# Gated delta attention and a mixture of experts on one core: no opening block, new orders in the groups, and the second pair's outer products beside level 0

## The chip, the cores and the metric

One core of a Trainium2 chip runs the whole program: TensorE (PE, with its weight loads PEld), VectorE (DVE), ScalarE (ACT), GpSimd (POOL) and SyncE (SP, which issues the loads and stores here). The metric is the time of one execution in microseconds, as a median over runs; lower is better.

## The reference, cut to what matters

The input is 8 sequences of 1024 tokens with 128 features, 16 groups of 512 tokens in all. The attention part computes for each of 8 heads (64 wide) a state that decays by a gate at each token:

```python
q, k, v = heads(xn @ Wq), heads(xn @ Wk), heads(xn @ Wv)
alpha = sigmoid(heads(xn @ Wa + ba))
k = k / maximum(norm(k), NORM_EPS)
def step(S, inp):
    q_t, k_t, v_t, a_t = inp
    S = a_t[..., None] * S + k_t[..., None] * v_t[..., None, :]
    return S, einsum('bhji,bhj->bhi', S, q_t)
out = outs @ Wo + residual
...
x = x + layernorm(attention(layernorm(x)))
x = x + layernorm(experts(layernorm(x)))     # top 2 of 8 experts, plus a shared one
```

## The kernel before

The attention part works on 16 groups (`g`) of 512 tokens, in one instruction stream for each engine, written out by hand and tied by counting semaphores. Nothing schedules it: an engine does its instructions in the order in which the program emits them, and waits where a count is short.

A group has two halves, `c` = 0 and 1, one for each two of the four head pairs (`n` = 0 to 3). Each half goes through seven levels `l` = 0 to 6 (runs of 1, 2, 4 up to 64 tokens). At a level TensorE multiplies keys and queries within runs into a PSUM tile L (`level`), VectorE multiplies keys and queries by products of gates (`update`, line 922), and masked copies (`merge`, lines 936 and 945) put the result of levels 0 to 4 into the attention tile AC. ScalarE copies AC into AT (`spread`) and the results of levels 5 and 6 straight from L (`place`, line 790). A half-level later may start only when these have run.

Beside the levels stands other work of the group, of the one before it and of the next, in a table of items, `BESIDE[c, l]`: `k`, `q`, `a`, `v` (projections of keys, queries, gates, values; three matmuls each, for a high and a low part), `s` (squares of keys summed for each head), `r` (keys transposed, which ScalarE copies to KTOK), `w` (attention within a tile), `kv` (outer products of keys and values for each tile of 128 tokens), `f` (attention from states), `o` (output projection), `t` and `x` (transposes of the next input, and of the input to the experts), `l` (routing logits). In an item the second number is the group, relative to `g`. A name like k3 or r1 below is an item with its `n`.

All items but `w`, `f` and `o` take turns on two PSUM banks, PJ0 and PJ1. So each waits for the reader of the item two before it: ScalarE (`take`) for `k`, `q`, `a`, `r`, `t`, `x`, `l`; VectorE for `s` (`key_squares`), `v` (`scale_values`) and `kv` (`states`, lines 977 and 979).

GpSimd does in each group, in this order: norms of the first keys (`key_norms`, line 878), the roots for the next input's normalisation, products of gates over runs (`gate_products`, line 872), norms of the other keys, products of queries and gates (`one_run`, line 859), the input's remainder, and the same start for the next group.

Ahead of all that stands a block of its own, which loads the weights, normalises and transposes group 0's input and splits input and weights into two parts. A block ends for every engine when the last has ended, SyncE with its loads among them. After the attention part come blocks for the experts, which the change doesn't touch.

Of the kernel before, what the change touches and what calls it, by code (L numbers as in the profile page):

```python
# [18 lines left out]
F32 = mybir.dt.float32  # L19
# [8 lines left out]
P = 128  # L28
# [29 lines left out]
LOADED = 7 + 2 * NP_  # L58
# [3 lines left out]
class AttentionSems:  # L62


    def __init__(self, sem):
# [43 lines left out]
                    self.exp_done, self.routed]  # L109

# [116 lines left out]
def build(nc, x, Wq, Wk, Wv, Wa, ba, Wo, gamma, beta, gate_w, w_gate, w_up, w_down, sw_gate, sw_up, sw_down,  # L227
# [4 lines left out]
    with top:  # L232
# [41 lines left out]
        load_w, load_c, load_sel = sem("load_w"), sem("load_c"), sem("load_sel")  # L274
# [97 lines left out]
        with att:  # L372
# [19 lines left out]
            NBA = sbuf(att, "NBA", [P, 4, NT])  # L392
            STA = sbuf(att, "STA", [P, 3, NT, 6])
# [81 lines left out]
            A = [AttentionSems(lambda name: sem(f"a{i}_{name}")) for i in range(2)]  # L475

            with nc.Block() as block:  # L477
                s = A[0]

                @block.sync  # L480
                def _(sp):
                    sp.dma_start(X[:, 0:NT, :], x_g[:, 0, :, :]).then_inc(load_first, 16)
                    for i, w in enumerate((Wq, Wk, Wv, Wa)):
                        sp.dma_start(RAW[:, i, :], w).then_inc(load_w, 16)
                    sp.dma_start(ident[:, :], c_ident).then_inc(load_c, 16)
                    with nc.allow_non_contiguous_dma(reason="small vectors put on partitions"):
                        sp.dma_start(BA[:, :], ba.rearrange("(n p) -> p n", p=P)).then_inc(load_c, 16)
                        sp.dma_start(GB[:, 0:1], gamma.rearrange("(p o) -> p o", o=1)).then_inc(load_c, 16)
                        sp.dma_start(GB[:, 1:2], beta.rearrange("(p o) -> p o", o=1)).then_inc(load_c, 16)
                        sp.dma_start(GW[:, :], gate_w.rearrange("e d -> d e")).then_inc(load_c, 16)  # L490
                    sp.dma_start(MASK[:, :], c_masks).then_inc(load_c, 16)
                    sp.dma_start(SELH[:, :], c_heads).then_inc(load_c, 16)
                    for j in range(NP_):
                        for half, head in enumerate(HEADS_OUT[j]):
                            sp.dma_start(WO[half * DH:(half + 1) * DH, j, :], Wo[head * DH:(head + 1) * DH, :]).then_inc(load_c, 16)
                    sp.dma_start(X[:, NT:, :].rearrange("p (g t) d -> p g t d", t=NT), x_g[:, 1:, :, :]).then_inc(load_rest, 16)
                    for i, (we, ws) in enumerate(((w_gate, sw_gate), (w_up, sw_up))):
                        sp.dma_start(GUR[:, i, 0:EF].rearrange("p (e f) -> p e f", f=F), we.rearrange("e d f -> d e f")).then_inc(load_ffn, 16)
                        sp.dma_start(GUR[:, i, EF:], ws).then_inc(load_ffn, 16)
                    sp.dma_start(RANK[:, :], c_rank).then_inc(load_ffn, 16)  # L500
                    sp.dma_start(WD[:, 0:FT, :], w_down.rearrange("e f d -> (e f) d").rearrange("(p t) d -> p t d", t=FT)).then_inc(load_ffn, 16)
                    sp.dma_start(WD[:, FT:FT + 2, :], sw_down[0:2 * P, :].rearrange("(t p) d -> p t d", p=P)).then_inc(load_ffn, 16)
                    sp.dma_start(WD[0:SF - 2 * P, FT + 2, :], sw_down[2 * P:SF, :]).then_inc(load_ffn, 16)
                    sp.wait_ge(load_c, LOADED * 16)

                @block.gpsimd
                def _(pool):
                    link = Link(pool, s.plink)
                    link(nc.gpsimd.memset(HALF[:, :], -0.5))
                    roots(pool, link, COMING, s.in_stat, 1, s.in_root)  # L510
                    nc.gpsimd.memset(AT[:, :, :, :, :], 0.0)
                    nc.gpsimd.memset(AC[:, :, :, :, :], 0.0)
                    pool.wait_ge(s.act_evac, 1)
                    nc.gpsimd.tensor_tensor(WL[:, 0:2, :], RAW[:, 0:2, :], WH[:, 0:2, :].bitcast(F32), ALU.subtract)
                    input_remainder(pool, s, 0, 1)

                @block.scalar
                def _(act):
                    act.wait_ge(load_w, 4 * 16)
                    nc.scalar.activation(WH[:, :, :], RAW, ACT.Copy).then_inc(s.act_evac, 1)  # L520
                    act.wait_ge(s.in_root, 1)
                    apply(TWICE, lambda t: group_tile(0, t), lambda t: XHAT[:, t, :]).then_inc(s.xhat_ready, 1)
                    apply(PLAIN[COMING], lambda t: group_tile(0, t), lambda t: X1[:, 0, t, :])
                    act.wait_ge(s.proj_done, 1)
                    take_input(act, s, OB[1][:, :], 0, 1)

                @block.tensor
                def _(pe):
                    pe.wait_ge(load_c, LOADED * 16)
                    pe.wait_ge(s.xhat_ready, 1)  # L530
                    for t in range(NT):
                        last = nc.tensor.transpose(OB[1][:, t * P:(t + 1) * P], XHAT[:, t, :], ident[:, :])
                    last.then_inc(s.proj_done, 1)

                @block.vector
                def _(v):
                    link = Link(v, s.link)
                    v.wait_ge(load_first, 16)
                    statistics(link, COMING, lambda t: group_tile(0, t), s.in_stat)
                    v.wait_ge(s.act_evac, 1)  # L540
                    nc.vector.tensor_tensor(WL[:, 2:4, :], RAW[:, 2:4, :], WH[:, 2:4, :].bitcast(F32), ALU.subtract)

            BESIDE = {(0, 0): [("r", -1, 2), ("r", -1, 3), ("w", -1, 2)],
                      (0, 1): [("k", 0, 2), ("w", -1, 3), ("kv", -1, 1)],
                      (0, 2): [("k", 0, 3), ("q", 0, 2)],
                      (0, 3): [("s", 0, 2), ("q", 0, 3)],
                      (0, 4): [("f", -1, 1), ("s", 0, 3), ("v", 0, 0), ("x", -2, 0)],  # L550
# [10 lines left out]
            LEADING = [(kind, 0, n) for kind, n in (("k", 0), ("a", 0), ("k", 1), ("q", 0), ("s", 0), ("q", 1), ("s", 1), ("a", 1), ("a", 2), ("a", 3))]  # L561
# [3 lines left out]
            plan = {(g, c, l): [(kind, g + later, n) for kind, later, n in BESIDE[c, l] if 0 <= g + later < NG] for g, c, l in STEPS}  # L565
# [19 lines left out]
            tile_of = lambda g: lambda t: group_tile(g % NG, t)  # L585

            with nc.Block() as block:
                s = A[1]

                @block.tensor  # L590
                def _(pe):
# [14 lines left out]
                    def project(it):  # L606
# [10 lines left out]
                        elif kind == "v":  # L617
                            toks = slice(n * P, (n + 1) * P)
                            last = split3(bank[:, :], XH[:, g % 2, toks], XL[:, g % 2, toks], WH[:, 2, :], WL[:, 2, :])
# [8 lines left out]
                        elif kind == "l":  # L628
                            pe.wait_ge(s.act_evac, nth_taken["x", g, 0])
                            for t in range(NT):  # L630
                                last = nc.tensor.matmul(bank[:, t * E:(t + 1) * E], XT2[:, t * P:(t + 1) * P], GW[:, :], start=True, stop=True)
# [86 lines left out]
                    def beside(it):  # L718
                        kind, g, n = it
                        if kind == "w":  # L720
                            within_tiles(g, n)
                        elif kind == "f":
                            from_states(g, n)
                        elif kind == "o":
                            if n == 0:
                                pe.wait_ge(s.ot_ready, half(g, 1) + 1)
                            output_tiles(s, OB[0], range(2 * n, 2 * n + 2))
                        else:
                            project(it)

                    for it in LEADING:
                        project(it)
# [9 lines left out]
                def _(act):  # L742
                    def take(it):
# [15 lines left out]
                        elif kind == "q":  # L759
                            if g:  # L760
                                act.wait_ge(s.q_one, (g - 1) * NP_ + n + 1)
                                act.wait_ge(s.lv_done, lv(g - 1, n // 2, 1, n % 2))
                            last = nc.scalar.activation(raw_queries(n), bank[:, :].rearrange("p (m s two) -> p m s two", two=2, s=2), ACT.Copy)  # L763
# [43 lines left out]

                    for it in LEADING:
                        take(it)
                    for g, c, l in STEPS:  # L810
                        if (c, l) == (0, BLOCKS):
                            spread(g, c)
                        if l == NL - 1:
                            place(g, c, BLOCKS)
                        for it in plan[g, c, l]:
# [5 lines left out]
                        if l == NL - 1:  # L821
                            place(g, c, l)
# [27 lines left out]
                def _(pool):  # L850
# [34 lines left out]

                    first_half(0)
# [586 lines left out]
```

## Time and profile before

| what | us |
|---|---|
| median of 3 runs | 1418.78 (1414.47 to 1424.3) |
| the profiled execution | 1415.12 |
| its span, first to last instruction | 1413.3 |
| TensorE busy in the span | 1291.6 |
| VectorE, GpSimd, ScalarE busy | 1022.1, 847.4, 818.2 |

The rows come from one profiled execution; 1.8 us of its time lie outside the span. Starts are counted from the span's start. In a row of the timeline the bracket tells how long the engine had been idle and what released it. Matmuls overlap, so their busy time is not time at their peak.

### The profile page before, as it was taken

The numbers are of one execution on the slowest core, as the hardware profiler recorded it, in microseconds if no ns is written. First come the engines' busy times: TensorE is split into PE (matmuls) and PEld (weight loads), VectorE is DVE, ScalarE is ACT, GpSimd is POOL, SyncE is SP. The second block draws the span as 40 slices with busy tenths as digits, with TensorE's granted clock in tenths as the row PEclk, the third lists the DMA queues.
The fourth block names the chain that finished last, engine by engine and source line by source line (L and its number), as shares of the span: only waits on it lengthen the run. The fifth ranks groups of instructions, "written<-read, shape, count | busy, mean of one in ns | idle before, by whom it ended". The sixth has DMA issues, their size and how long they took to land. (4 is left out here: it accounts for less than half of the span.)

```text
span 1413.3 us, 49286 instructions
## 1 busy us (share of the span) xinstructions
PE 1291.6 (91%) x20656; PEld 1028.8 (73%) x20656; DVE 1022.1 (72%) x2161; ACT 818.2 (58%) x1512; POOL 847.4 (60%) x934
## 2 busy tenths in 40 slices
PE   1899999999999999999999967799999999999997
PEld 0688777877877787777778755567777777777775
DVE  0698879788887978988888968666665656555564
ACT  2456566566656566565656553456566666665564
POOL 2655575566457556645755635367666767676675
PEclk9899999999999999999999978999999999999998
DMA  8000000000000000000000000000000000000000
GB/s 221 20 4 3 3 3 3 4 3 3 3 4 3 3 3 3 3 3 3 3 4 3 4 2 1 0 9 8 8 8 8 7 7 7 7 15 7 7 8 16
DMA packets 17687, 15.56 MB, mean 11 GB/s; under 512 B 2784, under 2 KB 14928, under 8 KB 17488
## 3 DMA queue, kind: packets, MB, share of 16 engines
q1 hardware_dynamic: 17488, 12.65, 3.2%
q8 instruction: 156, 2.56, 0.8%
q14 instruction: 43, 0.35, 0.1%
HBM read 8.45 MB, written 4.19 MB: 9 GB/s over the span
## 5 line engine op out<-in xcount | busy, mean ns | idle before, releaser
L1316 POOL TENSOR_TENSOR HGL<-HG,HGH 128x512 fp32r<-128x512 f32 x224 | 289.8, 1298 | 175.9 <-ACT HGH L1261 173.6
L922 DVE TENSOR_TENSOR Z<-Z,TT 128x512 f32<-128x512 f32 x384 | 286.6, 786 | 79.1 <-PE L L679 58.6
L1352 DVE TENSOR_TENSOR TU<-SG,U 128x512 f32<-128x512 f32 x176 | 119.8, 681 | 146.6 <-PE U L292 81.3
L1268 ACT ACTIVATE SG<-G 128x512 f32<-128x512 f32 x224 | 133.1, 594 | 116.9 <-PE G L292 116.9
L1261 ACT ACTIVATE HGH<-HG 128x512 fp32r<-128x512 f32 x224 | 140.8, 629 | 60.8 <-DVE HG L1356 56.6
L859 POOL TENSOR_TENSOR Z<-Z,AL 128x512 f32<-128x512 f32 x64 | 88.7, 1396 | 65.2 <-ACT Z L763 34.2
L757 ACT ACTIVATE Z<-PJ 128x512 f32<-128x512 f32 x64 | 38.4, 600 | 150.6 <-PE PJ L292 150.6
L1356 DVE TENSOR_TENSOR HG<-TU,C 128x512 f32<-128x512 f32 x176 | 120.9, 687 | 6.1
L290 PE MATMUL PJ<-XH,WL 128*128 128x512 f32 x192 | 94.7, 493 | 32.6 <-PEq L477 17.0
L676 PEld LDWEIGHTS L<-Z 64*64 64x64 f32 x6144 | 100.4, 136 | 28.7 <-issue 15.6
L421 POOL TENSOR_SCALAR VAR<-MVA 128x4 f32<-128x4 f32 x47 | 25.2, 535 | 153.4 <-DVE MVA L409 151.2
L676 PE MATMUL L<-Z 64*64 64x32 f32 x6144 | 111.3, 222 | 2.7 <-DVE Z L922 2.7
L945 DVE COPY_PREDICATED AC<-MASK,L 128x512 f32<-128x512 uint32 x128 | 110.1, 860 | 1.1
L290 PE MATMUL G<-XH,GUL 128*128 128x512 f32 x224 | 95.5, 426 | 7.7 <-PEq L1186 4.0
L1215 PE MATMUL Y<-HGH,WDL 128*128 128x512 f32 x224 | 93.9, 419 | 8.1 <-POOL HGL L1316 7.3
L290 PE MATMUL U<-XH,GUL 128*128 128x512 f32 x224 | 91.3, 408 | 9.6 <-DVE TU L1352 9.5
L872 POOL TENSOR_TENSOR TT<-TT 128x256 f32<-128x256 f32 (+2 forms) x192 | 86.0, 448 | 15.0
L878 POOL TENSOR_TENSOR RN<-N,HALF 128x16 f32<-128x16 f32 x32 | 94.2, 2943 | 0.8 <-DVE N L951 0.7
L291 PE MATMUL U<-XL,GUH 128*128 128x512 f32 x224 | 89.8, 401 | 0.0
L291 PE MATMUL G<-XL,GUH 128*128 128x512 f32 x224 | 89.2, 398 | 0.0
L292 PE MATMUL G<-XH,GUH 128*128 128x512 f32 x224 | 89.0, 397 | 0.0
L292 PE MATMUL U<-XH,GUH 128*128 128x512 f32 x224 | 89.0, 397 | 0.0
(187 smaller groups left out, 3178.4 us busy)
## 6 DMA issues: line engine op xcount, KB each, us to landing
out<-X SPq DMA_DIRECT2D x16, 256.0 KB, 2.3
GUR<-in_L_ffn_w_gate SPq DMA_DIRECT2D x1, 704.0 KB, 17.8
GUR<-in_L_ffn_w_up SPq DMA_DIRECT2D x1, 704.0 KB, 7.0
WD<-in_L_ffn_w_down SPq DMA_DIRECT2D x1, 704.0 KB, 6.6
X<-in_L_attn_x SPq DMA_DIRECT2D x1, 256.0 KB, 3.1
Z<-in_L_attn_Wq SPq DMA_DIRECT2D x1, 256.0 KB, 3.3
Z<-in_L_attn_Wk SPq DMA_DIRECT2D x1, 256.0 KB, 3.9
Z<-in_L_attn_Wv SPq DMA_DIRECT2D x1, 256.0 KB, 4.2
```

The lines of the kernel that those rows point to most:

```text
L290: nc.tensor.matmul(out, wl, xh, start=True, stop=False)
L291: nc.tensor.matmul(out, wh, xl, start=False, stop=False)
L292: return nc.tensor.matmul(out, wh, xh, start=False, stop=True)
L676: last = nc.tensor.matmul(out, keys(p, h, cols), seconds, start=True, stop=True)
L878: nc.gpsimd.tensor_tensor(RN[:, c, :, :].rearrange("p t h -> p (t h)"), N2[:, c, :, :].rearrange("p t h -> p (t h)"), HALF[:, 0:NT * 4], A ...
L922: nc.vector.tensor_tensor(z, z, run, ALU.mult).then_inc(s.up, 1)
L945: nc.vector.copy_predicated(out, mask, got).then_inc(s.merged, 1)
L1261: nc.scalar.activation(HGH[0:rows, n % RING, :], HG[0:rows, n % RING, :], ACT.Copy).then_inc(s.hgh_done, 1)
L1268: nc.scalar.activation(SG[0:rows, n % 2, :], G[n % 2][0:rows, :], ACT.Silu).then_inc(s.silu_done, 1)
L1316: nc.gpsimd.tensor_tensor(HGL[0:rows, n % RING, :], HG[0:rows, n % RING, :], HGH[0:rows, n % RING, :].bitcast(F32), ALU.subtract).then_inc ...
L1352: nc.vector.tensor_tensor(TU[:, n % 2, :], SG[:, n % 2, :], U[n % 2][:, :], ALU.mult).then_inc(s.tu_done, 1)
L1356: nc.vector.tensor_tensor(HG[:, n % RING, :], TU[:, n % 2, :], C[j][:, :], ALU.mult).then_inc(s.hg_done, 1)
```

## The change

The opening block is gone. Its work stands at the head of the same streams, with a semaphore for each load (`opening_loads`, `opening_act` and so on), in another order of loads and with the weights split one matrix at a time. The input's remainder moves from GpSimd to VectorE, and the second group's statistics, the plain copy of tile 0 and the masks' wait are placed behind it. Eight projections instead of ten come before level 0; two gates go beside levels 0 and 1 (`FOLLOWING`).

In the groups, `kv` of the second pair moves from level 1 to level 0; `s` of pairs 2 and 3 one level earlier, with VectorE's reading of them behind the masked copy of levels 2 and 3; `states` between the two masked copies of level 1; and the placing of level 6 ahead of that level's items on ScalarE.

```diff
-            BESIDE = {(0, 0): [("r", -1, 2), ("r", -1, 3), ("w", -1, 2)],
-                      (0, 1): [("k", 0, 2), ("w", -1, 3), ("kv", -1, 1)],
-                      (0, 2): [("k", 0, 3), ("q", 0, 2)],
-                      (0, 3): [("s", 0, 2), ("q", 0, 3)],
-                      (0, 4): [("f", -1, 1), ("s", 0, 3), ("v", 0, 0), ("x", -2, 0)],
+            BESIDE = {(0, 0): [("r", -1, 2), ("r", -1, 3), ("w", -1, 2), ("kv", -1, 1)],
+                      (0, 1): [("k", 0, 2), ("w", -1, 3)],
...
-            LEADING = [(kind, 0, n) for kind, n in (("k", 0), ("a", 0), ("k", 1), ("q", 0), ("s", 0), ("q", 1), ("s", 1), ("a", 1), ("a", 2), ("a", 3))]
+            LEADING = [(kind, 0, n) for kind, n in (("k", 0), ("a", 0), ("q", 0), ("k", 1), ("q", 1), ("s", 0), ("a", 1), ("s", 1))]
+            FOLLOWING = {(0, 0, 0): [("a", 0, 2)], (0, 0, 1): [("a", 0, 3)]}
...
+            def opening_pool(pool):
+                link = Link(pool, first.plink)
+                nc.gpsimd.memset(HALF[:, :], -0.5).then_inc(first.half_ready, 1)
+                nc.gpsimd.memset(AT[:, :, :, :, :], 0.0).then_inc(first.cleared, 1)
+                nc.gpsimd.memset(AC[:, :, :, :, :], 0.0).then_inc(first.cleared, 1)
+                pool.wait_ge(first.half_ready, 1)
+                roots(pool, link, COMING, first.in_stat, 1, first.in_root)
+
+            def opening_act(act):
+                def high(n):
+                    i = HIGH_ORDER[n]
+                    act.wait_ge(load_weight[i], 16)
+                    nc.scalar.activation(WH[:, i, :], RAW[:, i, :], ACT.Copy).then_inc(first.w_high, 1)
+
+                act.wait_ge(first.half_ready, 1)
+                nc.scalar.activation(WARM[:, :], HALF[:, 0:1], ACT.Sigmoid)
+                for n in range(3):
+                    high(n)
+                act.wait_ge(first.in_root, 1)
+                apply(TWICE, lambda t: group_tile(0, t), lambda t: XHAT[:, t, :]).then_inc(first.xhat_ready, 1)
+                high(3)
...
+            def opening_tensor(pe):
+                pe.wait_ge(load_ident, 16)
+                pe.wait_ge(first.xhat_ready, 1)
...
+                pe.wait_ge(first.xl_ready, 1)
+                pe.wait_ge(first.w_low, 3)
+                pe.wait_ge(load_small, 32)
+
+            def opening_vector(v):
...
+                v.wait_ge(load_first, 16)
+                statistics(link, COMING, lambda t: group_tile(0, t), first.in_stat)
+                for n in range(3):
+                    low(n)
+                v.wait_ge(first.xh_ready, 1)
+                nc.vector.tensor_tensor(XL[:, 0, :], XTMP[:, :], XH[:, 0, :].bitcast(F32), ALU.subtract).then_inc(first.xl_ready, 1)
+                low(3)
+                v.wait_ge(load_next, 16)
+                statistics(link, COMING, tile_of(1), s.in_stat)
...
                         if l == NL - 1:
                             place(g, c, BLOCKS)
+                            place(g, c, l)
                         for it in plan[g, c, l]:
...
-                        if l == NL - 1:
-                            place(g, c, l)
...
+                        if l == 1 and half(g, c):
+                            merge(g, c, l, lambda: states(g - 1 + c, 1 - c))
+                        elif l < BLOCKS:
                             merge(g, c, l)
+                        if c == 0 and l in (2, 3):
+                            key_squares(g, l)
```

How the instructions stand at three places, before first and then after.

The start on TensorE, with what each row waits for. Before:

```order
L532 MATMUL OB<-ident,XHAT 128x128 [waits a0_xhat_ready,load_c]
L532 MATMUL OB<-ident,XHAT 128x128 x3
L477 UNCONDITIONAL_BRANCH
L590 UNCONDITIONAL_BRANCH [waits barrier_Pool_Activation_PE_DVE_SP_release]
L290 MATMUL PJ<-XH,WL 128x512
```

After:

```order
L607 MATMUL OB<-ident,XHAT 128x128 [waits first_xhat_ready,load_ident]
L607 MATMUL OB<-ident,XHAT 128x128 x3
L308 MATMUL PJ<-XH,WL 128x512 [waits load_small,first_w_low,first_xl_ready]
L309 MATMUL PJ<-XL,WH 128x512
L310 MATMUL PJ<-XH,WH 128x512
```

The block's end between the transposes and the first projection is gone; the projection waits for its own operands.

The end of half c=0 on ScalarE: AT is placed from L, first level 5 (two rows of 32), then level 6 (64); XTMP and XH are the next input, KTOK the copies of keys. Before:

```order
L790 ACTIVATE AT<-L 32x16x32 x2
L434 ACTIVATE XTMP<-PJ,GB 128x512
L436 ACTIVATE XH<-XTMP 128x512
L790 ACTIVATE AT<-L 64x16x64
L779 ACTIVATE KTOK<-PJ 128x512 x2
```

After:

```order
L847 ACTIVATE AT<-L 32x16x32 x2
L847 ACTIVATE AT<-L 64x16x64
L453 ACTIVATE XTMP<-PJ,GB 128x512
L455 ACTIVATE XH<-XTMP 128x512
L836 ACTIVATE KTOK<-PJ 128x512 x2
```

Level 6's placing moved ahead of the input's two steps.

Levels 0 to 2 of half c=0 on TensorE, from w2 (OB, AT, V) on; the wide matmuls are k2 and k3, L with 64x2x32 is level 1, KTOK marks the outer products. Before:

```order
L698 MATMUL OB<-AT,V 64x128 x8
L672 MATMUL L<-Z 64x2x32 x32
L290 MATMUL PJ<-XH,WL 128x512
L291 MATMUL PJ<-XL,WH 128x512
L292 MATMUL PJ<-XH,WH 128x512
L698 MATMUL OB<-AT,V 64x128 x8
L642 MATMUL PJ<-V,KTOK 64x64 x16
L676 MATMUL L<-Z 64x32 x32
L290 MATMUL PJ<-XH,WL 128x512
```

After:

```order
L750 MATMUL OB<-AT,V 64x128 x8
L694 MATMUL PJ<-V,KTOK 64x64 x16
L724 MATMUL L<-Z 64x2x32 x32
L308 MATMUL PJ<-XH,WL 128x512
L309 MATMUL PJ<-XL,WH 128x512
L310 MATMUL PJ<-XH,WH 128x512
L750 MATMUL OB<-AT,V 64x128 x8
L728 MATMUL L<-Z 64x32 x32
L308 MATMUL PJ<-XH,WL 128x512
```

The outer products stand ahead of level 1 now. On VectorE, the states (S) that read them stand behind the two masked copies of level 1 before:

```order
L936 COPY_PREDICATED AC<-MASK,L 128x512
L945 COPY_PREDICATED AC<-MASK,L 128x256x2
L979 SCALAR_TENSOR_TENSOR S<-S,TT,PJ 128x64 x6
L922 TENSOR_TENSOR Z<-Z,TT 128x2x64x4 x2
L945 COPY_PREDICATED AC<-MASK,L 128x128x4
```

After:

```order
L995 COPY_PREDICATED AC<-MASK,L 128x512
L1040 SCALAR_TENSOR_TENSOR S<-S,TT,PJ 128x64 x6
L1006 COPY_PREDICATED AC<-MASK,L 128x256x2
L981 TENSOR_TENSOR Z<-Z,TT 128x2x64x4 x2
L1006 COPY_PREDICATED AC<-MASK,L 128x128x4
```

They moved between the copies.

## Rows read from the trace of the kernel before

**Rows 1.** Stretches: busy time of each engine (instructions), granted clock, DMA share, GB/s.
```profile
53.00:65.00 12.00, 12.00 (x212) 9.53 (x205) 6.87 (x13) 5.42 (x9) 10.71 (x13) 0.57 0.01 3
75.00:800.00 725.00, 691.27 (x16946) 570.69 (x16946) 608.30 (x1290) 435.98 (x788) 430.78 (x513) 1.00 0.01 3
434.20:454.20 20.00, 19.13 (x530) 16.22 (x530) 16.76 (x36) 12.54 (x24) 18.36 (x27) 1.00 0.02 5
```

**Rows 2.** The tile XHAT: durations in ns, first and last start in us.
```profile
L627 PE MATMUL PJ<-ident,XHAT x60: 271/272/328, 67.3 to 757.1; 128*128 128x128 f32 x60
```

**Rows 3.** Timeline of the start: start, us, engine, line, idle before.
```profile
7.60 1.91 ACT L520 ACTIVATE WH<-Z 128x2048 fp32r<-128x2048 f32 x1 [5.59 <-DMA Z<-in_L_attn_Wa]
...
7.96 0.20 POOL L424 TENSOR_TENSOR NBA<-NBA,RSA 128x8 f32<-128x8 f32 x1
...
8.11 1.80 POOL L511 MEMSET AT<- 128x2048 f32 x1
9.42 1.63 ACT L429 ACTIVATE XHAT<-X,NBA,RSA 128x128 f32<-128x128 f32 x4
...
14.39 11.78 SPq L498 DMA_DIRECT2D GUR<-in_L_ffn_w_gate  x1
...
14.56 1.11 PE L532 MATMUL OB<-ident,XHAT 128*128 128x128 f32 x4 [14.56 <-DMA WO<-in_L_attn_Wo]
15.71 0.78 ACT L434 ACTIVATE XTMP<-OB,GB 128x512 f32<-128x512 f32 x1 [3.12 <-PE OB L532]
...
17.22 1.26 POOL L440 TENSOR_TENSOR XL<-XTMP,XH 128x512 fp32r<-128x512 f32 x1 [4.11 <-ACT XH L436]
...
32.67 0.76 PE L290 MATMUL PJ<-XH,WL 128*128 128x512 f32 x1 [17.00 <-PEq L477]
```

**Rows 4.** Timeline of group 0, GpSimd.
```profile
42.74 1.29 POOL L859 TENSOR_TENSOR Z<-Z,AL 128x512 f32<-128x512 f32 x1 [2.32 <-ACT AL L769]
...
60.03 2.93 POOL L878 TENSOR_TENSOR RN<-N,HALF 128x16 f32<-128x16 f32 x1 [0.58 <-DVE N L951]
```

**Rows 5.** TensorE's waits in 12 groups (116.6 to 708 us): total, times, longest.
```profile
PE PJ L290 <- DVE S L979: 12.2, 12, 1.1
...
PE PJ L290 <- DVE V L962: 6.5, 12, 0.7
```

**Rows 6.** Timeline of group 8, values of half c=0.
```profile
454.24 0.69 DVE L962 TENSOR_TENSOR V<-PJ,RN 128x512 f32<-128x512 f32 x1 [0.58 <-POOL RN L878]
...
454.99 0.50 PE L290 MATMUL PJ<-WH,XL 128*128 128x512 f32 x1 [0.41 <-DVE V L962]
```

**Rows 7.** Timeline, keys transposed in half c=1, groups 8 and 15.
```profile
461.53 1.00 ACT L790 ACTIVATE AT<-L 64x1024 f32<-64x1024 f32 x1
461.56 0.48 PE L290 MATMUL PJ<-WH,XL 128*128 128x512 f32 x1
...
463.07 0.66 PE L650 MATMUL PJ<-ident,Z 128*128 128x128 f32 x4 [0.57 <-ACT KTOK L779]
...
809.15 0.47 PE L290 MATMUL PJ<-WH,XL 128*128 128x512 f32 x1
...
810.09 0.66 PE L650 MATMUL PJ<-ident,Z 128*128 128x128 f32 x4
```

**Rows 8.** Timeline of group 8, levels 1 and 2 of half c=0.
```profile
441.54 1.31 DVE L945 COPY_PREDICATED AC<-MASK,L 128x512 f32<-128x512 uint32 x1
...
443.57 0.59 ACT L758 ACTIVATE KSQ<-PJ 128x512 f32<-128x512 f32 x1
...
443.91 0.50 PE L290 MATMUL PJ<-XH,WL 128*128 128x512 f32 x1 [0.87 <-DVE S L979]
```

**Rows 9.** Timeline of group 8, half c=1.
```profile
469.73 0.97 PEld L631 LDWEIGHTS PJ<-GW,XT 128*128 128x128 f32 x8 [0.56 <-DVE S L979]
...
472.59 1.26 DVE L922 TENSOR_TENSOR Z<-Z,TT 128x512 f32<-128x512 f32 x2
...
477.82 3.27 DVE L922 TENSOR_TENSOR Z<-Z,TT 128x512 f32<-128x512 f32 x2 [0.79 <-PE L L679]
```

## What the change does to the time: a prediction

> **What bounds the kernel now.** I read the busy times of stretches of the span first, then the waits of TensorE in the middle of the attention part, then the timelines of the start, of group 0 and of one group (group 8, from 434 us). In 725 us of the attention part TensorE is busy 691.27 and VectorE, the next, 608.30 [rows 1]. The input transposes of the 15 groups 1 to 15 start between 67.3 and 757.1, so a group takes 49.3 us [rows 2], of which TensorE waits some 2.3. Time can come from two places only: a start in which TensorE does not work yet, and its waits in a group.
>
> The start is long. The first transposes run at 14.56, released by the last Wo load. The remainder of the input is ready at 18.48. Then TensorE sits until 32.67, released by the end of the block: SyncE is still issuing loads, one of them for 11.78 us [rows 3].
>
> In 12 groups TensorE waits 12.2 us for states (L979) and 6.5 for scaled values (L962) [rows 5]. These are not alike. The wait for values is the end of a GpSimd chain that hardly pauses: 18.36 of the 20 us from 434.2 to 454.2 are busy [rows 1], 27 instructions from the gate products to the key norms; VectorE's scaling waits for it 0.58, TensorE for that 0.41 [rows 6]. That chain begins when ScalarE has taken the gate a1. So a group has two halves: **from a1 to the second value projection** GpSimd sets the pace, and a TensorE wait removed there only makes the 0.41 longer; **from there to the next a1** TensorE sets it, and a removed wait counts in full.
>
> **The opening, term by term.** The block and its closing barrier go; each engine waits for just the load that it needs. What remains of the chain: the roots are done at 8.16. Then four normalised tiles, 1.63; they stood behind the 2048-wide copy of all weights, which ran from 7.60, when the fourth matrix had landed, to 9.51. The three copies that now come ahead need three of these matrices and a quarter each of its 1.91, so ScalarE is free for the tiles at about 8.2; they end at 9.85. The transposes take 1.11, to 11.0; affine step and rounding take the 1.5 from 15.71 to 17.22, to 12.5. The remainder moves from GpSimd (1.26) to VectorE, which does 512 columns of two operands in 0.63 [rows 9]; with latencies TensorE starts at 13.25 instead of 32.67: **19.4 us** [rows 3].
>
> What moves costs nothing as long as its cover holds. The clearing of AT (1.80) [rows 3] and of AC, half as wide, goes ahead of the roots, under GpSimd's wait for the statistics, which releases it only about 2.8 us before 8.16. ScalarE's table for the sigmoid now loads while ScalarE waits for weights. The second group's statistics, the mask load and the plain copy of tile 0 move behind the start and have until level 0, some 9 us later; without that cover they would cost 1.2 on VectorE and 1.6 on ScalarE. SyncE passes fewer issues before each load that is needed, and the foot-of-queue loads (11.78 us of issue) are needed by nobody before the last group.
>
> The projections ahead of level 0 go from ten to eight; gates 2 and 3 fill waits beside levels 0 and 1. Before, GpSimd began with the product behind a1 at 42.74, 10.1 us after TensorE's start [rows 4]. Without the table load on the way, and with q0 ahead of k1, I count 9.1. Group 0 goes through the GpSimd chain too, so this 0.95 counts, and the 0.58 that the last key norms waited at 60.03 [rows 4], as their squares come one level earlier: **1.5 us**. Opening in all 20.9. Bounds: 17, if a load gates the start some 4 us later, and 24, if group 0 also loses half of its stretch at the lower clock (53 to 65 us, granted 0.57) [rows 1].
>
> **The groups, term by term.** *The last level is placed ahead of the next input.* Before, ScalarE places (1.00 at 461.53) behind the input's two steps, the first key copy waits behind that, and TensorE behind the copy: v3 starts at 461.56, the second key transposes at 463.07, 1.51 apart. In the last group, which has no next input, the same pair starts at 809.15 and 810.09, 0.94 apart [rows 7]. The difference is 0.57, on the TensorE-paced half. The placing itself is hidden: ScalarE waits for the input's transposes at that point. I take 0.6 for 15 groups, **9.0 us**; bounds 0.3 and 0.75.
>
> *States between the two masked copies, half c=1.* The logits wait behind the states for their bank; their weights come 0.56 after the last ones where matmuls of that width follow each other 0.23 apart [rows 9], so 0.3 of it is a wait, in another group 0.2. States now run earlier by one masked copy (1.31) [rows 8], and the wait goes: 0.25 in 13 groups, **3.2 us**. VectorE is what is late next: its update at 472.59 hands level 4 a first half at 473.2 [rows 9], and TensorE, 0.85 earlier, would want it at about 473.4. It just fits.
>
> *Outer products beside level 0, states one masked copy earlier, squares one level earlier, half c=0.* This lies on the GpSimd-paced half. Before, q2 waits 0.87 for states [rows 8]. After, k3 takes that bank. Three delays are new: the placing (1.00) now stands ahead of gates 2 and 3, and the key transposes wait for their banks, about 0.4 by my count of ScalarE's queue (between 0 and 1.0); the states still end 0.3 to 0.6 after k3 could start, as level 1 is put off by the outer products; and q2 waits about 0.55 for ScalarE's two reads of k3 (0.59 each) [rows 8]. Counted through to the first value projection, TensorE arrives there within 0.1 us of before, and up to 0.41 would still vanish in the wait at 454.99. I take nothing; past that cover each 0.1 us costs 1.5 in all.
>
> **Sum.** 20.9 + 9.0 + 3.2 = 33.1. The profiled execution took 1415.1, which gives 1382.0; it lies 3.7 below the median of the runs shown, which gives 1385.7. I forecast **1384**.
>
> **Rivals.**
> *B, the groups give nothing.* The new waits of r2, k3 and q2 sum to 1.2 to 1.5 us where about 1.0 is removed. If they are 0.4 longer than that the cover is used up; at 1.2 longer the 12.2 us are gone: 1415.1 − 20.9 = 1394, or 1398 by the median. For it: three waits on two engines in a row. Against: the last of them has some 10 us to run out before the values.
> *C, the GpSimd chain itself changes length.* Two updates of VectorE take 1.26 us at 472.59 and 3.27 at 477.82, where GpSimd adds and multiplies beside them [rows 9]; one such meeting is worth 2 us, and VectorE's new order moves its updates against the chain. If it spares the chain, the wait of 0.41 shrinks as well: 15 × 0.4 = 6 more, 1378; if it adds as much, 1390. The page "SBUF — State Buffer" of the Trainium skill, section "SBUF: two separate sides", states that these two engines share one pair of ports as an exclusive lock, held for a whole instruction; by that rule the meetings, not the lengths of the queues, decide here, and the rows at 472.59 and 477.82 agree with it.
> *D, the start is not free.* Another load gates TensorE as the last Wo load did at 14.56: the start comes 5 us later, 1389.
> *E, slower.* TensorE's clock. From 53 to 65 us of group 0 the granted clock was 0.57, mostly the lower of its levels, while TensorE was busy for all 12 us [rows 1]. If the new waits at k3 and q2 bring that on in every group, 12 us at half rate hold up to 6 of loss: from 6 groups on the gain is gone, and all 15 give about 1470. Against: waits of the same size in groups 1 to 15 leave the clock at 1.00 [rows 1]. The Trainium skill's page "TensorE: Matmul & The Clock Gate", Part 1, says that an idle array falls to half rate until it has been busy again, which fits group 0.
>
> **Chances.** Forecast 0.56, B 0.16, C 0.16 (half each way), D 0.10, E 0.02. The range reaches from C's good side with the opening's 24 us (1371) to B by the median (1398). Only E, or B together with D, ends within 1% (14 us, about what a measurement of this kernel can tell) or above: faster 0.95, same 0.03, slower 0.02.
>
> **What would show it.** The first projection starts near 13 us and waits for the remainder, not for SyncE. The second key transposes start about 0.95 after v3. TensorE's wait for states stands at k3, under 0.7, with a new one for the squares at q2; the logits have none. The wait for values stays between 0.3 and 0.7. The input transposes lie 48.4 us apart. If they lie 49 or more apart, the half that I hold to be GpSimd's was TensorE's, or VectorE ran out; under 48, GpSimd's chain was not the bound.

## The result: 16 us gained where 35 were forecast

The changed kernel takes 1402.31 us (median of five runs, 1400.23 to 1408.76) against 1418.78 before: a ratio of 0.9889, 95% interval 0.9848 to 0.9931, so 10 to 22 us less. The forecast was 1384, its range ended at 1398.

**The start came nearly as forecast.** The timeline of the changed kernel, on ScalarE, TensorE and VectorE:

```profile
8.68 1.65 ACT L448 ACTIVATE XHAT<-X,NBA,RSA 128x128 f32<-128x128 f32 x4 [1.16 <-POOL NBA L443]
...
10.47 1.09 PE L607 MATMUL OB<-ident,XHAT 128*128 128x128 f32 x4 [10.47 <-ACT XHAT L448]
13.88 0.79 PE L308 MATMUL PJ<-XH,WL 128*128 128x512 f32 x1 [2.32 <-DVE XL L626]
...
13.14 0.69 DVE L626 TENSOR_TENSOR XL<-XTMP,XH 128x512 fp32r<-128x512 f32 x1 [4.88 <-ACT XH L600]
```

The first projection starts at 13.88 and waits for the remainder, where it started at 32.67 and waited for the end of the block [rows 3].

**The groups gave nothing.** The input transposes by tile, the rows that answer to [rows 2]:

```profile
L677 PE MATMUL PJ<-ident,XHAT x60: 271/272/329, 48.4 to 743.1; 128*128 128x128 f32 x60
```

They began at 67.3 and now begin at 48.4, 18.95 earlier by the timeline; the last ones are only 14.0 earlier. A period is the time from one group's input transposes to the next group's; the 14 periods between take 4.9 us more than before. Eleven ordinary ones take 49.43 each, where twelve of before took 49.56. The first two take 1.2 and 0.4 longer, and one takes 54.33. That one lies where the granted clock is halved; stretches of the changed kernel, columns as in [rows 1]:

```profile
75.00:275.00 200.00, 190.73 (x4743) 159.39 (x4741) 166.03 (x355) 119.08 (x212) 122.66 (x142) 1.00 0.01 3
...
280.00:290.00 10.00, 10.00 (x169) 8.90 (x170) 4.19 (x7) 5.34 (x12) 7.81 (x10) 0.50 0.01 3
291.00:740.00 449.00, 427.10 (x10457) 358.27 (x10451) 371.07 (x787) 274.09 (x491) 270.33 (x315) 1.00 0.01 3
```

After the last of these transposes 0.84 is gained. In the two profiled executions: −18.95 + 4.90 − 0.84 = −14.89, which is 1415.12 to 1400.23.

**The waits changed hands.** TensorE's waits in twelve groups (100 to 690 us), as in [rows 5], and one more row of the kernel before:

```profile
PE PJ L308 <- ACT KSQ L813: 8.9, 23, 0.4
PE PJ L308 <- DVE V L1023: 8.9, 10, 1.1
PE PJ L702 <- ACT AL L826: 4.7, 12, 0.4
PE PJ L308 <- DVE S L1040: 4.2, 12, 0.5
```

Before:

```profile
PE PJ L650 <- ACT KTOK L779: 6.9, 12, 0.6
```

The 12.2 for states have become 4.2, and the 6.9 for ScalarE's key copies are gone. But the 6.5 for scaled values are 8.9, and 13.6 for other reads of ScalarE are new (8.9 at a0 and q2, 4.7 at r2). All rows of these views sum to 26.6 before and 28.3 now. One group of the changed kernel on TensorE (input transposes at 396.81):

```profile
399.75 0.66 PE L702 MATMUL PJ<-ident,Z 128*128 128x128 f32 x4
...
405.90 0.95 PE L683 MATMUL PJ<-GW,XT 128*128 128x8 f32 x8
407.24 0.50 PE L308 MATMUL PJ<-XH,WL 128*128 128x512 f32 x1 [0.38 <-ACT KSQ L813]
...
428.83 0.50 PE L308 MATMUL PJ<-XH,WL 128*128 128x512 f32 x1 [0.18 <-DVE S L1040]
...
441.71 0.50 PE L308 MATMUL PJ<-WH,XL 128*128 128x512 f32 x1 [0.83 <-DVE V L1023]
```

r1 (399.75) no longer waits, and l (405.90) waits no more for states. But a0 (407.24) now waits for ScalarE's two reads of k0, and v1 (441.71) waits 0.83 where it waited 0.41 [rows 6].

GpSimd's chain in the same group, from the first key norms to the second, and a pair of VectorE's updates beside it:

```profile
424.46 2.94 POOL L937 TENSOR_TENSOR RN<-N,HALF 128x16 f32<-128x16 f32 x1
...
429.80 0.82 POOL L442 TENSOR_SCALAR NBA<-MVA 128x8 f32<-128x8 f32 x1
...
438.00 2.93 POOL L937 TENSOR_TENSOR RN<-N,HALF 128x16 f32<-128x16 f32 x1
...
429.79 1.32 DVE L981 TENSOR_TENSOR Z<-Z,TT 128x512 f32<-128x512 f32 x2
```

The instruction at 429.80 in group 8 of the kernel before:

```profile
443.64 0.26 POOL L423 TENSOR_SCALAR NBA<-MVA 128x8 f32<-128x8 f32 x1
```

Between the two norms GpSimd does the same 17 instructions in both kernels, with 1.08 us of pauses in both. Only their durations differ: they sum to 11.88 and 12.21 in turns before, to 12.45 and 12.55 now.

The reader can cut a period into three here: 27.65 from the input transposes (396.81) to the first norms, 13.54 to the second, 8.28 to the next input transposes (446.28). The same cuts of every kernel below are means of two neighbouring groups at full clock, since groups alternate:

| kernel | transposes to first norms | first to second norms | to next transposes | period |
|---|---|---|---|---|
| before | 28.14 | 13.13 | 8.27 | 49.54 |
| changed | 27.59 | 13.59 | 8.27 | 49.45 |
| x1 opening alone | 28.18 | 13.15 | 8.27 | 49.59 |
| x7 + placing | 28.02 | 13.15 | 8.27 | 49.44 |
| x6 + placing, c=1 states | 27.58 | 13.14 | 8.27 | 49.00 |
| x12 x6, logits ahead of k0 | 27.22 | 13.15 | 8.27 | 48.66 |
| x14 x12, x ahead of v0 | 27.22 | 13.14 | 7.67 | 48.04 |
| x8 opening, c=0 orders | 28.15 | 13.51 | 8.27 | 49.93 |

In every row but x14's TensorE waits for the scaled values in the last part, and there it is 8.27. So the change did win half a microsecond in the first part, and lost most of it in the second.

### The profile page after: what moved, and what is told of

It is laid out like the page before. It is cut to its first block and busy times, and to the rows that moved or that the text cites. A ratio compares the mean times of both kernels' runs of the same rounds, so it can differ in the third digit from the quotient of the medians.

```text
span 1398.4 us, 49291 instructions
## 1 busy us (share of the span) xinstructions
PE 1295.4 (93%) x20656; PEld 1040.3 (74%) x20656; DVE 1020.2 (73%) x2165; ACT 823.8 (59%) x1515; POOL 852.2 (61%) x932
## 5 line engine op out<-in xcount | busy, mean ns | idle before, releaser
L728 PEld LDWEIGHTS L<-Z 64*64 64x64 f32 x6144 | 103.3, 139 | 25.1 <-DVE Z L981 14.0
L728 PE MATMUL L<-Z 64*64 64x32 f32 x6144 | 114.4, 224 | 2.7 <-DVE Z L981 2.3
L308 PE MATMUL PJ<-XH,WL 128*128 128x512 f32 x192 | 95.8, 499 | 19.5 <-ACT KSQ L813 11.2
L440 POOL TENSOR_SCALAR VAR<-MVA 128x4 f32<-128x4 f32 x47 | 19.3, 410 | 152.9 <-DVE MVA L428 150.6
L931 POOL TENSOR_TENSOR TT<-TT 128x256 f32<-128x256 f32 (+2 forms) x192 | 88.9, 463 | 15.0
```

The source lines that it names most:

```text
L308: nc.tensor.matmul(out, wl, xh, start=True, stop=False)
L728: last = nc.tensor.matmul(out, keys(p, h, cols), seconds, start=True, stop=True)
```

## The experiments

Fifteen kernels. All ratios are to the kernel before, run on the same chip; diffs are against the changed kernel unless another is named. A "fall" is a stretch of 3 to 14 us at a granted clock of 0.50, the lower level (1.2 GHz), in one of the 14 periods and later than those of the start; each kernel has one or two there. Falls are counted in the profiled execution.

**x1, the opening alone.** `BESIDE`, the place of `place`, of `states` and of `key_squares` are those of before.

> The new opening with the old three orders in the groups. Theory 1 (the opening is the whole gain, the orders give about nothing in a steady group and bring the stretch at the lower clock near 280 us): first input transposes near 48.4 us, group period 49.3 as before, no stretch at 0.50 after group 0; 19 us below the kernel before, so 3 to 5 us below the changed kernel. Theory 2 (the orders do give, and the stretch at the lower clock comes to any kernel): about 14 us below the kernel before, and not below the changed kernel; if the forecast's terms held, 12 us above it.

Measured 1395.19, 0.9841 (0.9812 to 0.9871): 22.6 us, more than the whole change. Transposes at 48.25, period 49.6, no fall. Theory 1.

**x2, the orders alone**, behind the old block.

> The three new orders behind the old opening block. Theory 1: within 1 us of the kernel before without a stretch at the lower clock in a group, 4 to 6 us above it with one; group period 49.2 to 49.3; group 0 loses the 1 to 2 us that it loses in the changed kernel. Theory 2: the forecast's 12 us below the kernel before, or at least 5 of them.

Measured 1.0063 (1.0035 to 1.0092), 9 us slower: period 49.42, one fall, and it lies in the first period, which takes 54.95 where it took 46.31. Worse than theory 1 said.

**x3, norms first.**

```diff
-                        gate_products(g, 1)
                         key_norms(g, 1)
+                        gate_products(g, 1)
```

> The changed kernel with GpSimd's second key norms ahead of the gate products of c=1 and not behind them. Theory 1 (GpSimd's chain from a1 to the key norms sets the pace of c=0): TensorE's wait for scaled values, 1.1 us each in ten groups, falls under 0.4, the period falls from 49.45 to 48.7, and the run is some 10 to 12 us below the changed kernel. Theory 2 (TensorE's own chain sets the pace, the wait is only left-over): the same within 2 us, or slower where run products of c=1 come too late for level 0.

Measured 0.9961 (0.9934 to 0.9988), slower than the changed kernel. The wait for values halved (0.47 and 0.70, and 0.25 at the transposes) but the period without falls stayed at 49.6, and five groups have a fall. VectorE's updates of levels 5 and 6 rose from 1.29 to 2.03 and 2.70, as GpSimd's products now ran beside them. Neither theory had that.

**x4, late place in c=1.**

```diff
+                            if c == 0:
                                 place(g, c, l)
...
+                        if c and l == NL - 1:
+                            place(g, c, l)
```

> The changed kernel, but the last level of c=1 is placed behind the gates 2 and 3, as before the change; that of c=0 stays early. The new wait of r2 for ScalarE (0.39 us) goes. Theory 1: it lies on the half that GpSimd paces, so the wait for scaled values grows by as much and the time is that of the changed kernel within 2 us. Theory 2 (waits of TensorE count wherever they stand): 0.39 in 15 groups, 6 us below the changed kernel.

Measured 0.9898 (0.9857 to 0.9938), the same. r2's wait went, k3's and v1's grew, period 49.4. Theory 1.

**x5, a shorter chain.**

```diff
+                if lane == FED:
+                    nc.gpsimd.tensor_scalar(NBA[:, at, :], mean, -1.0, None, ALU.mult).then_inc(done, 1)
+                    return
...
+                nc.gpsimd.memset(RSA[:, PLAIN[FED], :], 1.0)
```

> The changed kernel with GpSimd's chain of c=0 cut: of the four instructions for the roots of the input of the experts three are left out (2.0 of 2.7 us), so that this input is no longer scaled by its deviation and the result is another. Theory 1 (GpSimd's chain from a1 to the second key norms paces c=0): the norms end 2 us earlier, TensorE's wait for values goes, the period of a group without a clock fall comes from 49.45 to about 48.5, some 12 us in all. Theory 2 (VectorE and GpSimd slow each other whenever they meet, so a shorter chain only moves the meetings, as with the norms first): the period stays above 49.2, and an update of level 5 or 6 takes over 2 us.

Measured 0.9895 (0.986 to 0.9929). Both theories show, in turns: periods of 48.14 and 50.33 alternate. On VectorE, the two groups (updates of level 5, then the scaling), and GpSimd and TensorE in the second:

```profile
435.74 1.29 DVE L985 TENSOR_TENSOR Z<-Z,TT 128x512 f32<-128x512 f32 x2 [1.14 <-PE L L735]
436.94 0.68 DVE L1027 TENSOR_TENSOR V<-PJ,RN 128x512 f32<-128x512 f32 x1
...
484.21 3.14 DVE L985 TENSOR_TENSOR Z<-Z,TT 128x512 f32<-128x512 f32 x2 [0.94 <-PE L L735]
487.27 0.68 DVE L1027 TENSOR_TENSOR V<-PJ,RN 128x512 f32<-128x512 f32 x1
...
483.86 2.95 POOL L922 TENSOR_TENSOR Z<-Z,AL 128x512 f32<-128x512 f32 x2
...
488.01 0.50 PE L308 MATMUL PJ<-WH,XL 128*128 128x512 f32 x1 [1.54 <-DVE V L1027]
```

In the first the shorter chain is a gain of 1.3 us, so it did pace the group. In the second GpSimd's next products start just ahead of the update, which takes 3.14 for 1.29, and TensorE waits 1.54.

**x6, without the orders of c=0.** `BESIDE`, `key_squares` and the `states` of c=0 as before; and in `vector`:

```diff
-                        if l == 1 and half(g, c):
-                            merge(g, c, l, lambda: states(g - 1 + c, 1 - c))
+                        if (c, l) == (1, 1):
+                            merge(g, c, l, lambda: states(g, 0))
```

> The changed kernel with the orders of c=0 undone (outer products, states, squares, queries and key blocks as before); the early placing and the states between the copies of c=1 stay. Theory 1 (the orders of c=0 lengthen GpSimd's chain by 0.55 us, which eats the 0.57 of the placing, and their waits at k3 and q2 bring the clock falls): from first to second key norms 13.0 us again, period 49.0, no stretch at half clock after group 0, some 7 us below the kernel with the opening alone, so about 0.980 of the kernel before. Theory 2 (the gain of the placing is lost on that half whatever its order): period 49.4 to 49.6, 0.984 to 0.985 of the kernel before.

Measured 1387.98, 0.9792 (0.9769 to 0.9815), 14 us below the changed kernel; norms 12.98 and 13.30 apart, period 49.0, no fall. Theory 1 in each number.

**x7, the placing alone** (x1 with `place` early).

> The new opening and the early placing, nothing else in the groups. By the forecast's term 0.57 us in 15 groups, 8.6 below the kernel with the opening alone: 0.978 of the kernel before. Theory 1: 0.45 a group, as GpSimd's chain begins that much earlier and does not get longer: 0.980, period 49.1. Theory 2: nothing, 0.984, period 49.4 to 49.6.

Measured 0.9868 (0.9843 to 0.9893). r1's wait goes as counted, but the logits then wait 0.62 for states, which come no earlier: 0.15 a group. In the profiled execution the first period and the last two also lose some to half clock. Theory 2, a little above its 0.984; the placing needs the states moved with it.

**x8, the orders of c=0 alone** (x1 with these).

> The new opening and the orders of c=0 alone: placing late, states of c=1 behind both copies. The forecast gave these nothing: 0.984 of the kernel before. Theory 1 (they lengthen GpSimd's chain and bring clock falls): period 49.5 to 50.1 where the clock stays up, one to three groups longer by 4 to 5 us with a stretch at half clock that starts 33 to 37 us behind the input transposes; 0.988 to 0.995 of the kernel before. Theory 2 (the clock falls for another reason than these orders): no such stretch, 0.984.

Measured 1.0015 (0.9993 to 1.0037): what the forecast took at nothing costs 25 us on the opening alone. Period 49.9, and five falls that cost their groups 3.6 to 4.5 us each. Theory 1, and above its range.

**x9, q2 ahead of s2.**

```diff
-                      (0, 2): [("k", 0, 3), ("s", 0, 2), ("q", 0, 2)],
+                      (0, 2): [("k", 0, 3), ("q", 0, 2), ("s", 0, 2)],
```

> The changed kernel with the queries q2 ahead of the sums of squares s2, so that q2 no longer takes the bank from which ScalarE still reads k3. In all kernels with the orders of c=0 the clock falls 32 to 35 us behind the input transposes, at k3's wait for states or at q2's wait for the squares (0.39). Theory 1 (it takes both waits, one soon after the other; a single one of 1.1 us in the kernel before does nothing): no stretch at half clock after group 0, period 49.4, 0.984 to 0.986 of the kernel before. Theory 2 (k3's wait alone, or something else of these orders): the stretches stay in one group or more, 0.988 to 0.992.

Measured 0.9931 (0.9901 to 0.9962). The second wait did not go: s2 now waits 0.48 for the same squares. Three falls stay. It tells the theories apart no further.

**x10 and x11, one part of c=0's orders each** (against x6).

```diff
-                      (0, 1): [("k", 0, 2), ("w", -1, 3), ("kv", -1, 1)],
+                      (0, 1): [("k", 0, 2), ("w", -1, 3)],
```

with `kv` at (0, 0) and `states` between the copies in x10; and in x11, with `s3` gone from (0, 4) and `key_squares` one level earlier:

```diff
-                      (0, 2): [("k", 0, 3), ("q", 0, 2)],
-                      (0, 3): [("s", 0, 2), ("q", 0, 3)],
+                      (0, 2): [("k", 0, 3), ("s", 0, 2), ("q", 0, 2)],
+                      (0, 3): [("q", 0, 3), ("s", 0, 3)],
```

> The new opening, placing and c=1 order, and of the orders of c=0 only that of the outer products and the states between the copies; squares and queries as before. Theory 1 (VectorE's states and copies, moved against GpSimd's short instructions for the roots, lengthen its chain): first to second key norms 13.5 us where the kernel without c=0's orders has 13.0, period 49.4, 0.983 of the kernel before. Theory 2 (the squares and their level are the cause): 13.0, period 49.0 or less, 0.979. No clock fall by either, as q2 has no second wait.

> The counterpart: of the orders of c=0 only s2 ahead of q2, s3 behind q3 and the squares one level earlier; outer products and states as before. Theory 1: first to second key norms 13.0 us, period 49.0, 0.979 of the kernel before. Theory 2: 13.5, period 49.4, 0.983. If both this and its counterpart come out at 0.979, the two lengthen the chain only together.

Measured 0.9964 (0.9946 to 0.9982) and 0.9845 (0.9818 to 0.9871). Each lengthens the chain: x11 from 13.14 to 13.35 to 13.7, x10 to 13.7 and 15.15 in turns. Both expectations named one culprit, and both parts are. x10's other expectation, no fall, failed: it has four. x11 has four too, in the slowest of its six executions. In one group of x10, GpSimd's short instructions and the VectorE work beside them:

```profile
531.45 1.42 POOL L442 TENSOR_SCALAR NBA<-MVA 128x8 f32<-128x8 f32 x1
...
533.24 1.41 POOL L440 TENSOR_SCALAR VAR<-MVA 128x4 f32<-128x4 f32 x1
...
531.44 1.32 DVE L981 TENSOR_TENSOR Z<-Z,TT 128x512 f32<-128x512 f32 x2
532.68 0.70 DVE L1006 COPY_PREDICATED AC<-MASK,L 128x512 f32<-128x512 uint32 x1
533.29 1.27 DVE L981 TENSOR_TENSOR Z<-Z,TT 128x512 f32<-128x512 f32 x2
...
544.24 0.69 DVE L1023 TENSOR_TENSOR V<-PJ,RN 128x512 f32<-128x512 f32 x1 [2.98 <-POOL RN L937]
```

and the same instructions in x6:

```profile
421.26 0.26 POOL L442 TENSOR_SCALAR NBA<-MVA 128x8 f32<-128x8 f32 x1
421.61 1.14 POOL L443 TENSOR_TENSOR NBA<-NBA,RSA 128x8 f32<-128x8 f32 x1
422.83 0.23 POOL L440 TENSOR_SCALAR VAR<-MVA 128x4 f32<-128x4 f32 x1
...
421.40 1.29 DVE L981 TENSOR_TENSOR Z<-Z,TT 128x512 f32<-128x512 f32 x2
422.60 0.70 DVE L1006 COPY_PREDICATED AC<-MASK,L 128x512 f32<-128x512 uint32 x1
```

An instruction of 4 or 8 elements takes 0.23 to 0.26 by itself or beside a masked copy (422.83), and 1.1 to 1.4 here where it falls into a pair of updates. In x10 two fall so, in x6 one. In the attention parts of all kernels together (95 to 790 us), 747 such `TENSOR_SCALAR` that meet no update take 0.19 to 0.29; 895 that meet one take up to 1.48, half of them 0.57 or more.

**x12, logits ahead of k0** (against x6).

```diff
-                      (1, 2): [("k", 1, 0), ("l", -2, 0), ("a", 1, 0)],
+                      (1, 2): [("l", -2, 0), ("k", 1, 0), ("a", 1, 0)],
```

> The kernel without the orders of c=0 (the best so far, 0.979), with the logits ahead of the key block k0 and not behind it, so that a0 does not take the bank from which ScalarE still reads k0 (its wait of 0.38 us, which ate what the logits had gained). Theory 1: the gain of the logits that the forecast counted comes out, 0.3 us in 13 groups, period 48.7, 0.976. Theory 2 (VectorE's updates of the last two levels of c=1, 3.3 us beside GpSimd's addition and product, are late anyway): period 49.0, 0.979.

Measured 1383.93, 0.9748 (0.9721 to 0.9775), period 48.66. Logits, k0 and a0 follow one another without a wait:

```profile
395.33 1.06 PE L683 MATMUL PJ<-GW,XT 128*128 128x8 f32 x8
396.25 0.48 PE L308 MATMUL PJ<-XH,WL 128*128 128x512 f32 x1
...
397.03 0.40 PE L308 MATMUL PJ<-XH,WL 128*128 128x512 f32 x1
```

Theory 1. The first part of the period is now 0.96 shorter than in x1, against 0.85 forecast for the placing and the logits together.

**x13, TensorE's part of x11 alone**, with VectorE's squares left late.

> The kernel without c=0's orders (0.979), with one edit of them on TensorE alone: s2 ahead of q2 and s3 behind q3, while VectorE keeps the squares where they were. Theory 1 (VectorE's order decides what GpSimd's short instructions run beside, so it alone lengthens the chain, and TensorE's order brings the clock falls): first to second key norms 13.0 to 13.3 us and period 49.0 where the clock stays up, with one stretch or more at half clock 32 to 36 us behind the input transposes; 0.980 to 0.984 of the kernel before. Theory 2 (TensorE's order shifts VectorE's updates too and does both): 13.4 to 13.7 us, period 49.4, 0.983 to 0.986.

Measured 1.0062 (1.0038 to 1.0087). By neither theory: q3 takes the bank of s2, which VectorE now reads late, and waits for it:

```profile
445.47 0.50 PE L308 MATMUL PJ<-XH,WL 128*128 128x512 f32 x1 [1.03 <-DVE N L1012]
```

The chain is 14.1 to 14.5 and eight groups have a fall. As a test of the two engines it fails, since it brings a wait of its own.

**x14 and x15, x ahead of v0**, in x12 and in the changed kernel (shown).

```diff
-                      (0, 4): [("f", -1, 1), ("v", 0, 0), ("x", -2, 0)],
+                      (0, 4): [("f", -1, 1), ("x", -2, 0), ("v", 0, 0)],
```

> The fastest kernel so far (0.975, logits ahead of k0), with the transposes for the experts' input ahead of the first value projection and not behind it: the second value projection then takes a bank that ScalarE empties, not the one that waits for the key norms. Theory 1 (GpSimd's chain paces a group only through this bank): TensorE's wait for scaled values (0.42 and 0.62 us) goes, the period falls from 48.66 to 48.1, 0.970 of the kernel before. Theory 2 (VectorE's scaling, or the third projection, is as late): the wait moves to the third projection or to the input transposes, period 48.6, 0.975.

> The same edit in the changed kernel itself, whose chain is 0.5 us longer and whose wait for values is 0.5 to 1.1 us. Theory 1: the wait goes, the period falls from 49.45 to 48.6 and the stretches at half clock stay; 0.980 of the kernel before, near the forecast of 0.976. Theory 2: the wait moves, 0.988.

Measured 1374.07, 0.9674 (0.9646 to 0.9702), and 1398.1, 0.9849 (0.9796 to 0.9903). In both TensorE's wait for scaled values is gone; in x14, x and then v1:

```profile
424.19 0.63 PE L677 MATMUL PJ<-ident,XH 128*128 128x128 f32 x4
...
428.08 0.47 PE L308 MATMUL PJ<-WH,XL 128*128 128x512 f32 x1
```

Periods 48.04 and 48.4, and 7.67 and 7.06 in place of 8.27. In x15 three groups have a fall and keep back some 14 us. Theory 1 for both by wait and period, though x15's interval does not exclude theory 2's 0.988; x14 is the fastest of all, 0.9674 against the changed kernel's 0.9889, some 30 us.

## Why the prediction missed, step by step

| step | forecast | measured |
|---|---|---|
| start of the first projection | −19.4 | −18.8 |
| group 0 | −1.5 | −0.2 up to the next input transposes; +1.6 in the two periods behind |
| placing, 15 groups | −9.0 | r1's wait of 0.57 gone, as counted; 0.15 a group when alone (x7) |
| logits, 13 groups | −3.2 | gained at l, lost again at a0 |
| both, to the first norms | −0.85 a group | −0.55 a group |
| orders of c=0 | 0 | +14 (x6 against the changed kernel) |

**The opening** held: 22.6 us by x1 with an interval of 18 to 27 (19.5 between the profiled executions), against 20.9. It was 0.6 late, most of it since ScalarE's tiles waited for GpSimd's roots until 8.68, where 8.2 was counted. Group 0 gave little: its first product behind a1 came 9.2 after the start, as counted, but its stretch at the lower clock moves and changes length from kernel to kernel (10 us before, 14 in the changed one).

**The logits' term** missed a bank. Items take turns on two, so with the logits' wait gone a0 waits 0.38 for ScalarE's reads of k0. x12 shows that this was all: with k0 and l exchanged, the forecast's 0.85 comes out, and 0.1 more.

**The step that failed is "I take nothing" for the orders of c=0.** I counted TensorE's waits through to the values and found them level. The trace bears that out: v0 starts 39.77 behind the input transposes, 0.5 earlier than before. But that half is GpSimd's, as the forecast said itself, and I did not count the change along GpSimd's chain. There VectorE's updates, moved against it, stretch its short instructions: 13.59 for 13.13. Between the profiled executions of the changed kernel and x6 lie 13.8 us: 6.3 are the longer periods (0.4 to 0.5 a group at full clock, 1.2 in the first two), 4.9 one fall, 2.6 lie ahead of the first input transposes and behind the last and were not traced. The longer chain is the bad side of rival C, which I gave half of 0.16.

The time came out nearest to rival B, but not for B's reason: TensorE was not late at v0. And the sign that I named for 49 us or more between input transposes, that this half was TensorE's or VectorE ran out, pointed to the wrong engine. The range's lower end, 1371, does not come out of its terms either: 1415.1 − 24 − 9.0 − 3.2 − 6 is 1373.

**A further 5 us of the 14 is the clock**, rival E's place though not its reach: one fall in the changed kernel's profile, one to five in the other kernels with orders of c=0 (eight in x13), none in x1, x6, x12 and x14. But x7 has two without these orders. The granted clock falls right here:

```profile
276.17 0.50 PE L308 MATMUL PJ<-XH,WL 128*128 128x512 f32 x1 [0.53 <-DVE S L1040]
...
276.97 0.95 PE L687 MATMUL PJ<-SELH,KSQ 128*128 128x2 f32 x8
278.31 0.79 PE L308 MATMUL PJ<-XH,WL 128*128 128x512 f32 x1 [0.39 <-ACT KSQ L813]
```

The projection at 278.31 takes 0.79 where the one ahead took 0.50. I had argued against E that waits of that size leave the clock up; so they do by themselves (1.1 us in x1). That it takes two waits fell too: x11 has one, 0.50, and falls. Nor do the two waits decide: 0.51 to 0.53 and 0.39 stand in the same places of five other groups of the changed kernel, which have no fall. Stretches of x11, ahead of a fall and in it (TensorE is busy 32.16 of 33 us, then all 8):

```profile
195.00:228.00 33.00, 32.16 (x832) 26.36 (x830) 30.45 (x66) 18.96 (x34) 17.03 (x19) 1.00 0.01 4
230.00:238.00 8.00, 8.00 (x154) 6.98 (x156) 4.43 (x8) 4.26 (x10) 7.03 (x12) 0.50 0.01 3
```

and at the third of its four falls, on TensorE:

```profile
528.92 1.05 PE L687 MATMUL PJ<-SELH,KSQ 128*128 128x2 f32 x8 [0.50 <-DVE S L1040]
```

x6 waits as long and does not fall; there the wait stands ahead of q2, and s2 comes a projection and a level later. What the changed kernel, x8 and x11 share is a wait directly beside s2; the two of x7 begin behind a wait beside the logits. No run tests that alone, and x10's stand elsewhere, behind a wait of 2.8. That the orders bring the clock down is shown by the mean granted clock of every execution: 0.950 to 0.971 in x8 against 0.975 to 0.982 in x1, and 0.967 to 0.974 in the changed kernel against 0.980 to 0.984 in x6. They are not the only thing that does, as x7 shows, and executions of the kernel before lie between 0.971 and 0.983. By what they do it stays open. The Trainium skill's page "TensorE: Matmul & The Clock Gate", Part 1, has an idle array fall to half rate; x1's single wait of 1.1 us without a fall shows that the length of one wait does not decide it here. The prediction said that this page fits group 0; it does so loosely, since TensorE had waited at most 0.88 us at a time there from its start at 32.67 to the fall at 53.9, and stayed at 0.50 for 10 us while it was busy throughout.

**That GpSimd paces c=0** held: 8.27 behind the second norms in seven of the table's eight rows, x4's removed wait worth nothing, x5's first group 1.3 faster. (x3 does not decide it, as its updates became longer.) It holds TensorE only through the bank that v1 shares with v0, as x14 shows; I had taken that wait for a property of the chain.

## What to carry to other kernels

Count a moved step along the chain that paces its stretch, not along the engine whose wait it removes: here TensorE's sum for that half came out and the time was lost on GpSimd and by the clock. Before crediting a removed wait, look who used the bank before the next item; and where the pacing chain meets the other engine through one buffer, putting another item between the two uses can be worth more than shortening the chain.

## What the runs showed of the hardware

A GpSimd instruction on 128x4 took 0.23 us, and 1.41 where it fell into a pair of VectorE updates (1.27); beside a masked copy it stayed at 0.23. The other way round the pair took 3.14 for 1.29 beside GpSimd's products. The Trainium skill's page "SBUF — State Buffer", section "SBUF: two separate sides", tells of a pair of ports that one of the two holds for a whole instruction, on VectorE where both operands come from SBUF; these rows agree, the updates being such and the masked copies not. A fall of TensorE's clock cost 0.6 (x13) to 4.9 us (the changed kernel) of a group of some 50 us.
